# A reordered prologue for a two-layer attention and feed-forward kernel: low-rank factors, keys, first queries, values; wider loads; sums in pairs

**Trace summary.** How to read it: one execution, slowest core, us unless ns; L and a number is a source line. 1 busy time by engine, 2 the same in 40 slices (tenths; PEclk the granted TensorE clock), 3 DMA queues, 4 the chain that set the end, 5 groups by cost and what they waited for, 6 DMA issues and landing times.

```text
span 852.6 us, 15383 instructions
## 1 busy us (share of the span) xinstructions
PE 742.2 (87%) x5402; PEld 426.7 (50%) x5402; DVE 620.1 (73%) x1306; ACT 355.0 (42%) x683; POOL 286.3 (34%) x334
## 2 busy tenths in 40 slices
PE   0976879999999999979869998899989999899994
PEld 0732423333333333322336665576767777677772
DVE  6613798677676776795599898887977986786703
ACT  0312215565555665676004434435353443433231
POOL 4022331112212121242105565457535424244331
PEclk9988778999999999999979999999999999999998
DMA  9399789536273652454452488441484111110200
GB/s 271 62 190 274 239 223 213 119 81 127 64 160 77 138 116 46 115 156 119 118 159 26 113 154 187 128 69 68 104 151 57 26 38 27 25 50 2 50 26 25
DMA packets 141644, 93.66 MB, mean 110 GB/s; under 512 B 112072, under 2 KB 119112, under 8 KB 141368
## 3 DMA queue, kind: packets, MB, share of 16 engines
q1 hardware_dynamic: 135136, 76.09, 40.0%
q10 hardware_dynamic: 6208, 11.28, 4.1%
q0 software_dynamic: 240, 5.51, 3.1%
HBM read 48.73 MB, written 29.04 MB: 91 GB/s over the span
## 4 chain that ended last, share of the span: by engine, by line
PE 58%; DVE 10%; DMA 9%; SPq 7%; POOL 5%; ACT 5%; issue 5%; DVEq 0%; ACTq 0%; POOLq 0%
PE ps L1247 20%; PE ps L1269 9%; PE ps L1553 9%; PE ps L1517 6%; PE ps L1530 6%; PE ps L1225 5%; DMA arena<-qp_d 4%; DVE mx L1404 3%; DMA qp_d<-arena 2%; POOL arena L1084 2%; SPq L401 2%; POOL arena L1078 2%; ACT arena L1492 2%; DMA arena<-arena 1%; SPq L1296 1%
## 5 line engine op out<-in xcount | busy, mean ns | idle before, releaser
L1247 PE MATMUL ps<-arena 128*128 128x256 f16 (+1 forms) x1952 | 235.1, 277 | 6.6 <-DMA arena<-arena 6.6
L1247 PEld LDWEIGHTS ps<-arena 128*128 128x128 f16 (+1 forms) x1952 | 195.0, 101 | 48.9 <-issue 7.4
L1492 ACT ACTIVATE arena<-ps 128x1024 f32<-128x1024 f32 (+7 forms) x256 | 162.1, 653 | 108.3 <-PE ps L1530 105.6
L1404 DVE TENSOR_REDUCE mx<-ps 128x1 f32<-128x512 f32 (+1 forms) x256 | 157.4, 655 | 36.7 <-PE ps L1520 19.0
L1078 POOL TENSOR_TENSOR arena<-arena 128x256 f32<-128x256 f32 (+1 forms) x100 | 85.2, 852 | 230.4 <-ACT arena L969 227.8
L1517 PE MATMUL ps<-arena 96*128 (+4 forms) x384 | 128.1, 351 | 23.7 <-DMA arena<-qp_d 8.0
L1269 PE MATMUL ps<-arena 128*128 128x512 f16 (+2 forms) x488 | 122.1, 380 | 18.3 <-POOL arena L1084 17.8
L1530 PE MATMUL ps<-arena 99*128 (+4 forms) x384 | 123.0, 334 | 7.4 <-ACT arena L1492 7.0
L1387 POOL TENSOR_SCALAR_AFFINE_SELECT arena<-arena 128x512 f32<-128x512 f32 x64 | 42.1, 658 | 213.8 <-ACT arena L1492 213.8
L1553 PE MATMUL ps<-arena 128*32 128x256 f32 (+1 forms) x1280 | 96.8, 374 | 4.2 <-POOL arena L1387 2.5
L1517 PEld LDWEIGHTS ps<-arena 96*128 96x128 bf16 (+1 forms) x384 | 38.4, 100 | 113.8 <-issue 63.6
(11 more groups left out here) (160 smaller groups left out, 838.1 us busy)
## 6 DMA issues: line engine op xcount, KB each, us to landing
arena<-qp_d SPq DMA_DIRECT2D x48, 128.0 KB, 5.3
lora_d<-arena ACTq DMA_DIRECT2D x20, 256.0 KB, 4.0
arena<-lora_d SPq DMA_DIRECT2D x10, 512.0 KB, 5.3
w1n_d<-arena SPq DMA_DIRECT2D x10, 512.0 KB, 3.8
arena<-rec_d SPq DMA_DIRECT2D x32, 128.0 KB, 2.6
qp_d<-arena SPq DMA_DIRECT2D x12, 256.0 KB, 3.8
w1dn_d<-arena SPq DMA_DIRECT2D x4, 704.0 KB
arena<-in_L_ffn_down_w_dram SPq DMA_DIRECT2D x4, 688.0 KB, 7.3
```

The source lines that it names most:

```text
L1247: last = nc.tensor.matmul(ps[0:h, b, CH * o:CH * (o + 1)], w(t[0])[:, kt, ht * P:ht * P + h], xt[:, c, t[1], kt, :], start=(kt, t) == (0, ...
L1404: nc.vector.reduce_max(to[:, h, t:t + 1], s_bank(g, u)[:, 0:w], mybir.AxisListType.X).then_inc(s_taken, 1)
L1492: nc.scalar.activation(probs[:, kt % 2, h, kt * P:T], st_bank(h).rearrange("p b n -> p (b n)")[:, kt * P:T], ACT.Exp, scale=HD ** -0.5).th ...
```

**Starting point.**

- time, median of 3: 855.95 us (854.34 to 857.74)
- profiled execution, its own time: 854.31 us
- span of the profile: 852.6 us
- TensorE matmul busy: 742.2 us (87%)
- VectorE busy: 620.1 us (73%)
- ScalarE busy: 355.0 us (42%)
- GpSimd busy: 286.3 us (34%)

**Computes.**

```python
def L0_attn(x, Wq, Wkv, Wo, bo):
    q = (x @ Wq).reshape(b, t, H, HD).transpose(0, 2, 1, 3)          # H = 32, HD = 16
    kv = (x @ Wkv).reshape(b, t, G, 2, HD).transpose(2, 3, 0, 1, 4)  # G = 8
    k, v = (each group's k and v serve 4 heads)
    scores = jnp.where(causal, -jnp.inf, jnp.einsum('bhqd,bhkd->bhqk', q, k))
    weights = jax.nn.softmax(scores * (1.0 / HD ** 0.5), axis=-1)
    return jnp.einsum('bhqk,bhkd->bhqd', weights, v) ... @ Wo + bo

def L1_ffn(x, gate_w, up_w, down_w, gate_a, gate_b, ...):            # RANK = 16, 1376 hidden
    gate = x @ gate_w.T + (x @ gate_a.T) @ gate_b.T
    up = x @ up_w.T + (x @ up_a.T) @ up_b.T
    hidden = silu(gate) * up
    return hidden @ down_w.T + (hidden @ down_a.T) @ down_b.T

x = x + layernorm(L0_attn(layernorm(x), ...))
x = x + layernorm(L0_ffn(layernorm(x), ...))
x = x + layernorm(L1_attn(layernorm(x)))
x = x + layernorm(L1_ffn(layernorm(x), ...))
```

**Change tried.** SyncE loads the low-rank factors right behind x, ahead of wkv and wq; Wo comes after the first queries' loads. The stacked low-rank rows (`lora_at`) are stacked behind the store of the keys, and the transpose for the down factors (`down_bt`) later still, on a semaphore of its own. TensorE projects keys, then the first queries, then the values. The early scores take two tiles, in the last two projections. The queries of group 1 are loaded right behind those of group 0. The order of TERMS lets three loads in BLOCKS stand for six, with the columns of Wq and of the keys permuted so that each partition reads one contiguous run. ScalarE loads the first four low-rank weights ahead of the projections. ScalarE no longer waits for the low-rank stores ahead of the groups (it does after group 0), and GpSimd does ahead of its two casts. SUM_SLOTS puts the weighted sums in pairs.

```diff
--- before.py
+++ after.py
@@ -8,7 +8,8 @@
 NT, ND = T // P, D // P
 H, G, HD = 32, 8, 16
 REP = H // G
-TERMS = ((0, 0), (0, 1), (1, 0), (1, 1), (0, 2), (2, 0))
+TERMS = ((0, 0), (0, 1), (0, 2), (1, 0), (1, 1), (2, 0))
+BLOCKS = ((0, 0, 3), (1, 3, 2), (2, 5, 1))
 QROWS = HD * len(TERMS)
 MROWS = 3
 RING = 3
@@ -71,7 +72,8 @@
 
 
 UNITS = units_before(NT)
-EARLY_UNITS = units_before(1)
+EARLY_TILES = 2
+EARLY_UNITS = units_before(EARLY_TILES)
 AHEAD_UNITS = UNITS + units_before(LEAD)
 
 
@@ -264,7 +266,7 @@
         w0_cast = [sem(f"w0_cast{i}") for i in range(3)]
         w0_loaded = [sem(f"w0_loaded{i}") for i in range(3)]
         lora_added = sem("lora_added")
-        lora_clear, lora_split, lora_stacked = sem("lora_clear"), sem("lora_split"), sem("lora_stacked")
+        lora_clear, lora_split, lora_stacked, down_stacked = sem("lora_clear"), sem("lora_split"), sem("lora_stacked"), sem("down_stacked")
         lora_w_loaded = [sem(f"lora_w_loaded{i}") for i in range(4)]
         down_loaded, down_ready, down_taken, down_stored = sem("down_loaded"), sem("down_ready"), sem("down_taken"), sem("down_stored")
         down_lora_w = down_w_in
@@ -408,7 +410,14 @@
             sp.wait_ge(lora_split, 1)
             bs = lora_bs.rearrange("p n c -> p (n c)")
             sp.dma_start_transpose(lora_bt[:, :, :], bs[:, 0:2 * N1 * P]).then_inc(lora_stacked, 16)
-            sp.dma_start_transpose(down_bt[:, :, :], bs[:, 2 * N1 * P:]).then_inc(lora_stacked, 16)
+
+        def sp_lora_down(sp):
+
+            bs = lora_bs.rearrange("p n c -> p (n c)")
+            sp.dma_start_transpose(down_bt[:, :, :], bs[:, 2 * N1 * P:]).then_inc(down_stacked, 16)
+
+        def sp_lora_rows(sp):
+
             for t, (_, piece) in enumerate(TERMS):
                 sp.dma_start(lora_at[RANK * t:RANK * (t + 1), :], lora_ap[0:RANK, piece, :]).then_inc(lora_stacked, 16)
 
@@ -1106,6 +1115,8 @@
         def down_product(pe, g, part):
 
             k0, k1 = DOWN_PARTS[part]
+            if part == 0:
+                pe.wait_ge(down_stacked, 16)
             if part >= 2:
                 pe.wait_ge(down_taken, len(DOWN_PARTS) * (g - 1) + part - 1)
             nc.tensor.matmul(down_bank(part)[:, 0:k1 - k0], down_bt[0:QROWS, g - 1, :],
@@ -1291,9 +1302,10 @@
 
         def load_q(sp, g):
 
-            for s, (qp, _) in enumerate(TERMS):
-                src = qp_d[qp].rearrange("(g h d) t -> g d h t", g=G, h=REP)
-                sp.dma_start(qt6[HD * s:HD * (s + 1), g % RING, :, :], src[g]).then_inc(qt_loaded, 16)
+            for qp, s, n in BLOCKS:
+                src = qp_d[qp:qp + 1].rearrange("a (g d h) t -> g a d (h t)", g=G, h=REP)
+                sp.dma_start(qt6[HD * s:HD * (s + n), g % RING, :, :].rearrange("p h t -> p (h t)"),
+                             src[g].broadcast_to([n, HD, REP * T])).then_inc(qt_loaded, 16)
 
         def maxima_hop(sp, g, hop):
 
@@ -1342,7 +1354,7 @@
                 if shape > 0:
                     sp.wait_ge(st_ready, 32 * g)
                 else:
-                    sp.wait_ge(qt_loaded, 2 * 16 * len(TERMS))
+                    sp.wait_ge(qt_loaded, 2 * 16 * len(BLOCKS))
                 load_q(sp, g + 2)
             if 1 <= g <= ND:
                 down_row_load(sp, g - 1)
@@ -1494,6 +1506,8 @@
                                          ACT.Exp, scale=HD ** -0.5).then_inc(p_ready, 1)
                     if (kt, h) == OUT_STEP and shape > 0:
                         take_o(act, g - 1)
+            if shape == 0:
+                all_lora_stored(act)
 
         def scores(pe, g, pos, piece, first):
 
@@ -1502,7 +1516,7 @@
             heads, k0, k1, diagonal = row_units(qt)[u]
             u = u + units_before(pos)
             if u == 0 and i == 0:
-                pe.wait_ge(qt_loaded, 16 * len(TERMS) * (g + 1))
+                pe.wait_ge(qt_loaded, 16 * len(BLOCKS) * (g + 1))
             n = UNITS * g + u
             if i == 0:
                 if isinstance(g, int) and EARLY_UNITS <= n < AHEAD_UNITS:
@@ -1568,8 +1582,7 @@
                     if to:
                         scores(pe, *to, slot, False)
                     scores_t(pe, g, kt, h, half if halves == 2 else 1, shape)
-                    if slot in SUM_SLOTS[kt]:
-                        i = SUM_SLOTS[kt].index(slot)
+                    for i in [i for i, at in enumerate(SUM_SLOTS[kt]) if at == slot]:
                         if kt > 0:
                             weighted(pe, g, kt - 1, i, shape)
                         elif shape > 0:
@@ -1581,20 +1594,16 @@
                 pe.wait_ge(down_taken, len(DOWN_PARTS) * g)
 
 
-        SUM_SLOTS = ((2,), (3, 4, 6, 7), (3, 4, 6, 7), (3, 5, 7), (1, 2, 3), (2, 3), (2, 3), (2,))
+        SUM_SLOTS = ((2,), (4, 4, 7, 7), (4, 4, 7, 7), (4, 6, 6), (1, 3, 3), (2, 2), (2, 2), (2,))
 
         @block.sync
         def _(sp):
             for half in range(2):
                 sp.dma_start(x[:, 4 * half:4 * half + 4, :], x_in[0].rearrange("(t p) d -> p t d", p=P)[:, 4 * half:4 * half + 4, :]).then_inc(x_loaded[half], 16)
+            sp.wait_ge(lora_clear, 1)
+            sp_lora(sp)
             sp.dma_start(wkv, Wkv.rearrange("(c p) n -> p c n", p=P)).then_inc(wkv_loaded, 16)
             sp.dma_start(wq, Wq.rearrange("(c p) n -> p c n", p=P)).then_inc(wq_loaded, 16)
-            for upper in range(2):
-                half = slice(upper * D // 2, (upper + 1) * D // 2)
-                sp.dma_start(wo[upper * P // 2:(upper + 1) * P // 2, :, :],
-                             Wo[half, :].rearrange("(c p) n -> p c n", p=P // 2)).then_inc(wo_loaded, 16)
-            sp.wait_ge(lora_clear, 1)
-            sp_lora(sp)
             sp_lora_stack(sp)
 
             for j in range(1 + ND):
@@ -1603,22 +1612,28 @@
                     dst = kp_d[i] if j == 0 else qp_d[i, (j - 1) * P:j * P, :]
                     sp.dma_start(dst, pc[i][:, j % 2, :]).then_inc(pieces_stored[j % 2], 16)
                 if j == 0:
+                    sp_lora_rows(sp)
                     sp.wait_ge(pieces_stored[0], 48)
-                    for s, (_, kp) in enumerate(TERMS):
-                        sp.dma_start(kt6[HD * s:HD * (s + 1), :, :],
-                                     kp_d[kp].rearrange("(g d) t -> d g t", g=G)).then_inc(kt_loaded, 16)
+                    for _, s, n in BLOCKS:
+                        sp.dma_start(kt6[HD * s:HD * (s + n), :, :].rearrange("p g t -> p (g t)"),
+                                     kp_d[0:n].rearrange("a (d g) t -> (a d) (g t)", g=G)).then_inc(kt_loaded, 16)
                 if j == 1:
                     sp.wait_ge(pieces_stored[1], 48)
                     load_q(sp, 0)
-                    sp.wait_ge(qt_loaded, 16 * len(TERMS))
+                    sp.wait_ge(qt_loaded, 16 * len(BLOCKS))
+                    load_q(sp, 1)
+            sp_lora_down(sp)
+            for upper in range(2):
+                half = slice(upper * D // 2, (upper + 1) * D // 2)
+                sp.dma_start(wo[upper * P // 2:(upper + 1) * P // 2, :, :],
+                             Wo[half, :].rearrange("(c p) n -> p c n", p=P // 2)).then_inc(wo_loaded, 16)
             sp.wait_ge(pieces_stored[0], 48 * 3)
             sp.wait_ge(pieces_stored[1], 48 * 2)
-            sp_early(sp)
-            load_q(sp, 1)
             for hop in range(3):
                 maxima_hop(sp, 0, hop)
 
             sp_group(sp, 0, 0, 0, 0)
+            sp_early(sp)
             all_lora_stored(sp)
             for g, (i, n0, n1) in enumerate(((1, 0, N0 // 2), (1, N0 // 2, N0), (2, 0, N0 // 2), (2, N0 // 2, N0)), 1):
                 sp_group(sp, g, 1)
@@ -1665,6 +1680,7 @@
             pool.wait_ge(ones_ready, 1)
             pool.wait_ge(v_ready, 1)
             pool_lora(pool)
+            all_lora_stored(pool)
             pool.dma_start(w16_d[1], up_t).then_inc(w0_cast[1], 16)
             pool.dma_start(w16_d[2], down_t).then_inc(w0_cast[2], 16)
             for_groups(pool, pool_group)
@@ -1697,8 +1713,8 @@
             lora_pieces(dve, link)
 
             for j in range(1 + ND):
-                if j == ND:
-                    row_max(dve, 0, 0)
+                if j > ND - EARLY_TILES:
+                    row_max(dve, 0, j - 1 - ND + EARLY_TILES)
                 b = j % 2
                 dve.wait_ge(piece0, j + 1)
                 nc.vector.tensor_tensor(res[:, b, :], ps[:, 2 + 2 * b:4 + 2 * b, :].rearrange("p b n -> p (b n)"), pc[0][:, b, :],
@@ -1707,7 +1723,7 @@
                 link(nc.vector.tensor_copy(pc[1][:, b, :], res[:, b, :]))
                 nc.vector.tensor_tensor(pc[2][:, b, :], res[:, b, :], pc[1][:, b, :], ALU.subtract).then_inc(pieces_ready, 1)
 
-            for pos in range(1, NT):
+            for pos in range(EARLY_TILES, NT):
                 row_max(dve, 0, pos)
             max_pieces(dve, 0)
             for pos in range(LEAD):
@@ -1730,12 +1746,14 @@
         @block.scalar
         def _(act):
             act.wait_ge(wkv_loaded, 16)
```

(25 more changed lines are left out.)

**Predicted.** In the prologue, TensorE was taken to wait three times on transfers, with VectorE the limit from about 98 us. 856 us less 10 in the prologue and 3 in the loop gave 843, likely between 832 and 854.

**Effect.** The kernel now needs 7.3% more time.

The changed kernel takes 919.86 us (median of 10 runs, 914.99 to 924.22) against 857.73 us for the kernel before: a ratio of 1.0735, with a 95% interval of 1.0706 to 1.0763. It is 62 us slower, where 13 us faster was forecast. The profiled execution has a span of 918.2 us, 65.6 more than before.

The account below looks back on a forecast made before the run.

Parts of the forecast that it names:

- the waits on queries in the prologue: Prologue: TensorE's 2.78 us wait on group 0's queries and VectorE's 1.36 us wait on group 1's both go.
- The low-rank factors no longer queue behind the weights: Prologue: SyncE's 15.26 us stall no longer delays these factors; keys and first queries are stored some 10 us earlier.
- The stall might pass to the key weights: Prologue, strongest counter-case: first projection starts some 12 us after 27.46, giving 858 us; chance of slower overall 0.08.
- The projections end 6 us earlier, and the prologue 10 us: Prologue: shorter TensorE waits end the projections some 6 us earlier; with VectorE's savings about 10 us.
- The wait on the stacked rows: Prologue, TensorE: 3 of the 5.22 us go, as the stacked rows now follow the key store.
- the 4.53 us wait on the low-rank weights' stores: Prologue, TensorE: 2 of the 4.53 us wait go.
- the second early tile: Prologue, projection 3: adds about 2 us to TensorE.
- five maxima fewer behind the projections: Prologue, VectorE: five row maxima of about 0.6 us move forward from behind the projections, 3 us.
- The pairs of weighted sums gain 3 us: Loop: a pair may hide 0.07 us, some 64 pairs 4 us; counted as 3 because VectorE waits may eat part.

**Why the prediction was wrong.**

The main cause of the measured outcome, 62 us slower, is the form of the three wide loads of queries: their outermost dimension, the repetition of 3 or 2, keeps them on so few DMA engines that each group's queries land about 9 us after TensorE needs them. With the two dimensions exchanged, the 16 rows of a head outside and the repetition inside, and all else of the change kept, the kernel took 846.29 us against 857.4 before (ratio 0.9883); with these loads alone put into the kernel before, it took 928.85.

How many engines a load uses also fits the landing times. 768 KB are loaded for a group. Six loads without repetition, with an outermost dimension of 2, put 384 KB on each of two engines: 20.0 us from issue to landing. The changed kernel's loads put 128 KB (3 engines) and 128 KB (2 engines) and 8 KB (16 engines) on the fullest: 264 KB, if the three loads begin with the same engines, and 16.9 us (232.21 to 249.10 us). Six loads with a dimension of 4 give 192 KB: 11.6 us. With 16 the three loads landed 5.1 to 5.8 us after the issue of each. That is 15.6 to 19.2 KB per us and engine in the three slow cases. The trace does not number the engines, but it lists the packets with their times, and during one group's loads the count of 8 KB packets under way at one time follows the outermost dimension: two during 17.4 us with 2, four during 9.1 us with 4, three during 8.5 us and then two and one in the changed kernel, sixteen during 3.1 us with 16. The share of the engines' time agrees: 16.3% of 16 engines, 2.6 engines, while the changed kernel's loads ran with little beside them.

The Trainium skill, in "DMA: Bandwidth & Descriptors", section "Rules for kernel authors", states this rule: an outermost dimension of size c below 16, such as a leading repetition of c copies, confines a transfer to at most c engines. These runs agree: for nearly all of a group's loading no more than two of the loads' packets were under way at one time with 2, and no more than four with 4.

Point by point:

- *The wide loads were given no price.* This is the step that failed. The prediction counted the waits on queries in the prologue as gone (2.78 us on group 0's, 1.36 us on group 1's) and has no term for the time of a wide load, in the prologue or in the loop: it put the change of their form at nothing, without a reason, and named it in none of its rivals. Measured: the wait for group 0's queries became 17.59 us, and five waits in the loop made 45.4 us, where the kernel before waited 2.0 us on queries in the loop.
- *The loss was larger than the waits.* The loop grew by 58.0 us, of which 43.4 are added waits of TensorE on queries (45.4 against 2.0). Of the other 14.6 us, TensorE's busy time in the loop made 6.5 (258.6 us against 252.1), its waits on ScalarE's exponentials 3.2 (10.2 against 7.0) and those on GpSimd 4.3 (5.6 against 1.3). The matmuls ran longer: the granted clock of TensorE, in the mean of the loop's middle, was 0.88 of 2.4 GHz where it had been 0.98, and the matmuls of the scores took 358 ns instead of 333 in the mean. The loop began 8.8 us later, behind the 17.59 us wait and a 14.14 us landing of a low-rank store, for which TensorE stood 4.36 us in projection 4. That store was under way together with the loads of group 1's queries; whether they slowed it was not tried by itself, but with the two dimensions exchanged TensorE did not stand for the low-rank stores in the projections. The loop's middle before and then after (length, busy time of TensorE, its weight loads, VectorE, ScalarE and GpSimd, then granted clock, DMA share and GB/s):

```profile
205.00:400.00 195.00, 178.66 (x1541) 63.65 (x1543) 148.08 (x286) 121.71 (x189) 43.74 (x57) 0.98 0.50 115
```

```profile
205.00:465.00 260.00, 206.37 (x1758) 83.17 (x1756) 162.67 (x318) 132.33 (x210) 48.49 (x62) 0.88 0.36 94
```

- *The low-rank factors no longer queue behind the weights.* Right: SyncE's stall fell from 15.26 to 3.52 us, and the store of the keys was issued at 40.15 us instead of 50.14, that of the first queries at 47.60 instead of 58.14, 10 us earlier as forecast.
- *The stall might pass to the key weights and cost 12 us, 858 us in all.* (That sum leaves out the 3 us for the pairs.) It did pass, but cost 1.2: they landed in time for the first projection to start at 28.70 us instead of 27.46.
- *The projections end 6 us earlier, and the prologue 10 us.* Too much, even with the two dimensions exchanged. Then the copy of the last projection was made at 92.93 us instead of 93.61, 0.7 us earlier, and the loop began at 128.4 us instead of 132.0, 3.6 us earlier. The wait on the stacked rows fell from 5.22 to 1.15 us and the 4.53 us wait on the low-rank weights' stores (through ScalarE) went whole; both gave more than was counted (3 and 2 us). The mis-sized term is the wait on the first queries: the second early tile needs them one projection sooner, and TensorE waited 8.76 us for them in projection 3, where it had waited 2.78 us in projection 4. The store of these queries still took 11.95 us to land (13.89 before). A wait of 2.79 us on VectorE's row maxima, in projection 4, is new. What the prologue gained is mostly on VectorE, which has five maxima fewer behind the projections (3 us) and no wait for group 1's queries.
- *The pairs of weighted sums gain 3 us.* Not settled: with the two dimensions exchanged the kernel took 846.29 us, and with the pairs taken out as well 850.16 us. That is 3.9 us, by the ratios to the kernel before 1.9, and the intervals overlap. A pair took 1.00 us from its start to the next matmul, and a single sum 0.57, so a pair saves 0.14 us, not the 0.07 that were forecast; 64 pairs would make 9 us, of which no more than 4.9 was seen, in the loops of one profile each. Which wait took the rest was not tried.

Without this form of the loads the time would have come out as forecast, but in part by luck: the forecast said 843 us of 856, a ratio of 0.985, and with the two dimensions exchanged it was 0.9883 (0.9827 to 0.9940). In the profiles that kernel gained 8.2 us: 3.6 in the prologue, where 10 were counted, 3.3 in the loop (269.7 us long instead of 273.0), where 3 were, and 1.3 behind the loop, where nothing was counted.

**What to carry to other kernels.**

Write the source of a load so that its outermost dimension is large, 16 here, and put a repetition inside; three loads of 8 KB runs with a leading repetition of 3 and 2 took 16.9 us where six loads of 2 KB runs had taken 8.6 (242.43 to 251.03 us). When fewer and wider transfers replace many, look at the share of the DMA engines during one, not only at bytes and runs: here a long landing at a low share (16.3%) was the mark of few engines. And price a prefetch by its slack: here the 16.9 us load was waited for some 9 us, so it had about 8 us before it was needed, and all of its growth beyond that came back in every group.

**What the runs showed of the hardware.**

A slow load holds up small transfers that are issued behind it: the 16 KB store of the denominators, issued next but one behind the queries, was waited for up to 16.5 us in the changed kernel, 6.4 us before and 6.5 us with the two dimensions exchanged.

And the granted clock of TensorE fell with the waits. In the changed kernel TensorE stood from 194.6 to 203.9 us; from 203.9 to 207.7 us it worked without a pause at a granted clock of 0.50, the lower of its two levels (1.2 GHz), and from 207.9 to 232 us at 1.00 (2.4 GHz). Before, the clock was 1.00 all through stretches of the loop such as 205 to 240 us. Over the middle of the loop it was 0.88 with the slow loads, 0.98 before and 0.96 with the two dimensions exchanged, so that stalls of 9 us in a group of 46 us also cost the work behind them.
